# Causal mask by a GpSimd selection on the probabilities, and two key subtractions moved to VectorE

**Profiler page.** One profiled execution on the slowest core, in us unless ns is written; L12 is line 12 of the kernel. 1 busy time (PEld: TensorE's weight loads), 2 busy tenths in 40 slices (PEclk: granted clock), 3 DMA queues, 4 the chain that ended last, 5 costly groups with the idle time before them and its releaser, 6 DMA issues. The chain is left out here.

```text
span 1121.1 us, 24147 instructions
## 1 busy us (share of the span) xinstructions
PE 1035.7 (92%) x7880; PEld 481.5 (43%) x7888; DVE 846.2 (75%) x1930; ACT 601.6 (54%) x697; POOL 162.2 (14%) x231
## 2 busy tenths in 40 slices
PE   2679999994699999999999999999999999899998
PEld 1335555552133333333333333333333332688887
DVE  7946666656789988888888888888888870655555
ACT  2414444453056666666666666667666678432222
POOL 7565332232000000000000000000000000410000
PEclk9969999997599999999999999999999999699999
DMA  5454656777432112131121311312112100000000
GB/s 147 140 155 141 233 187 204 237 248 229 156 133 54 36 46 64 38 71 36 42 65 36 69 37 36 71 36 65 42 36 71 36 2 1 1 1 10 10 9 9
DMA packets 54656, 90.83 MB, mean 81 GB/s; under 512 B 7825, under 2 KB 38825, under 8 KB 54225
## 3 DMA queue, kind: packets, MB, share of 16 engines
q1 hardware_dynamic: 54608, 90.21, 28.2%
HBM read 50.46 MB, written 38.13 MB: 79 GB/s over the span
## 5 line engine op out<-in xcount | busy, mean ns | idle before, releaser
L1302 DVE TENSOR_REDUCE x_pmax<-ring 128x1 f32<-128x400 f32 (+1 forms) x1024 | 527.9, 568 | 73.2 <-PE ring L1149 53.0
L1264 ACT ACTIVATE x_probs<-S 128x1024 f32<-128x1024 f32 (+1 forms) x416 | 425.4, 1024 | 230.9 <-PE S L1192 226.8
L1149 PE MATMUL ring<-x_k,x_q 102*128 102x400 bf16 (+1 forms) x1024 | 253.7, 342 | 10.0 <-DMA x_v<-scr_v 9.7
L1169 PE MATMUL U<-x_probs,x_v 128*9 128x256 f32 (+1 forms) x3328 | 257.9, 382 | 0.2
L1192 PE MATMUL S<-x_q,x_k 108*128 108x512 bf16 (+1 forms) x832 | 253.1, 386 | 0.6 <-ACT x_probs L1264 0.2
L1149 PEld LDWEIGHTS ring<-x_k,x_q 102*128 102x128 bf16 x1024 | 100.6, 98 | 146.4 <-DVE x_pmax L1302 27.5
L1192 PEld LDWEIGHTS S<-x_q,x_k 108*128 108x128 bf16 (+1 forms) x832 | 52.7, 99 | 155.5 <-issue 147.1
L1169 PEld LDWEIGHTS U<-x_probs,x_v 128*9 128x9 f32 (+1 forms) x3328 | 49.5, 88 | 129.9 <-issue 125.4
L797 ACT ACTIVATE s_probs<-S 128x1024 f32<-128x1024 f32 x64 | 51.7, 812 | 79.8 <-PE S L737 78.7
L1278 POOL TENSOR_TENSOR x_mparts<-x_nmax,x_zero 128x8 bf16<-128x8 f32 x32 | 6.5, 202 | 606.9 <-DVE x_nmax L1306 606.9
L1512 ACT ACTIVATE e_silu<-S 128x512 f32<-128x512 f32 x64 | 38.3, 598 | 100.6 <-PE S L1447 100.4
(11 more groups left out here) (172 smaller groups left out, 909.4 us busy)
## 6 DMA issues: line engine op xcount, KB each, us to landing
scr_ks<-c_k SPq DMA_DIRECT2D x48, 400.2 KB, 6.3
x_k<-scr_ks SPq DMA_DIRECT2D x32, 600.4 KB
scr_v<-c_v SPq DMA_DIRECT2D x8, 936.0 KB, 7.6
x_v<-scr_v SPq DMA_DIRECT2D x32, 234.0 KB
c_ctx<-in_ctxT SPq DMA_DIRECT2D x8, 800.5 KB, 6.3
e_wd<-scr_ks_self SPq DMA_DIRECT2D x8, 384.0 KB, 4.0
x_q<-scr_qs SPq DMA_DIRECT2D x64, 48.0 KB
scr_qs_self<-x_k SPq DMA_DIRECT2D x10, 256.0 KB, 3.8
```

Source lines behind the costliest of these rows:

```text
L1149: pe.matmul(ring[r][:, 0:CW[c]], qb[g][rows, par, j, qt * P:(qt + 1) * P], kb[g][rows, j, CO[c]:CO[c] + CW[c]], start=True, stop=True)\
L1169: mm = pe.matmul(U[32 * t:32 * t + VW, 0:T], vv[g][0:m, kt, t, :], probs[0:m, (g * KT + kt) % 4, j, par * T:(par + 1) * T], start=(kt == 0 ...
L1264: act.activation(probs[0:m, u % 4, :, :], S[0:m, u % 2, :, :], ACT.Exp)\
L1302: dve.tensor_reduce(pmax[:, par, 2 * j + qt, c:c + 1], ring[r][:, 0:CW[c]], AX.X, ALU.max).then_inc(drained, 1)
```

**Old kernel.**

| what | value |
|---|---|
| median time | 1120.38 us |
| the profiled execution: time, span | 1122.85 us, 1121.1 us |
| PE, DVE, ACT, POOL busy, share of the span | 92%, 75%, 54%, 14% |
| first and last exponential of self-attention start | 77.4 us, 254.2 us |
| PE / DVE / ACT / POOL busy in 186 to 214 us (28 us) | 26.50 / 18.70 / 12.44 / 10.54 us |
| granted clock of PE in that stretch | 1.00 |
| exponentials of self-attention | 64, 51.7 us, 812 ns of one |

**Reference program.**

```python
scores = jnp.einsum('bhqd,bhkd->bhqk', q, k) / jnp.sqrt(8)
causal = jnp.tril(jnp.ones((T, T), dtype=bool))
scores = jnp.where(causal[None, None, :, :], scores, -jnp.inf)
attn = jax.nn.softmax(scores, axis=-1)
out = jnp.einsum('bhqk,bhkd->bhqd', attn, v)
...
K = _split_heads(key @ wk + bk)      # cross-attention: key is the context, 1601 tokens a batch
```

**Patch.** The column pass adds no mask. After each exponential GpSimd sets the probabilities of the key tile's own 128 queries to zero where the key comes after the query, in four blocks of 128 columns, and the values wait for that. The two subtractions of the context keys are issued by VectorE, behind the ring jobs of units 2 and 6, and no longer by GpSimd.

```diff
-    def pool_rest(self, pool, i, b, first):
+    def vector_rest(self, dve, i, b, first):
...
-    def pool_third(self, pool, i, b):
+    def vector_third(self, dve, i, b):
...
                 def values(n, u, s, gn):
-                    pe.wait_ge(exped, n + 1)
+                    pe.wait_ge(cut, n + 1)
...
                         for j in range(2):
-                            pe.matmul(S[:, u % 2, j, 0:2 * w], kb..., qb...,
-                                      start=True, stop=False, skip_group_check=True)
-                            mm = pe.matmul(
-                                S[:, u % 2, j, 0:2 * w].rearrange("p (c q) -> p c q", c=2)[:, :, 0:P],
-                                identb[:], mask[:, 1, 0:2, :], start=False, stop=True,
-                                skip_group_check=True)
+                            mm = pe.matmul(S[:, u % 2, j, 0:2 * w], kb..., qb...,
+                                           start=True, stop=True)
...
+                def cut_keys(n, u):
+                    w = T - (u % 2) * P
+                    part = probs[:, u % 4, :, 0:2 * w].rearrange("p j (c q) -> p j c q", c=2)[:, :, :, 0:P]
+                    pool.wait_ge(exped, n + 1)
+                    pool.sem_inc(seen, 1)
+                    pool.affine_select(out=part, in_=part, pattern=[[0, 2], [0, 2], [1, P]], base=0,
+                                       channel_multiplier=-1, compare_op=ALU.is_ge, fill=0.0)\
+                        .then_inc(cut, 1)
...
                 def batch(b, s, half, first, last):          # GpSimd
-                    context.pool_rest(pool, s, b, first)
                     n = base(b, first)
                     for u in range(SU):
+                        cut_keys(b * SU + u, u)
                         ...
-                    context.pool_third(pool, s, b)
...
                             k += 1                            # VectorE, behind the ring jobs of u
+                        if u == 2:
+                            context.vector_rest(dve, s, b, first)
+                        if u == 6:
+                            context.vector_third(dve, s, b)
                         if u == 6 and not first:
                             dve.wait_ge(drained, done)
                             norm_stats(dve, next_norm, x, b - 1)
```

**Effect.** The kernel now needs 2.9% more time.

The kernel after takes 1154.4 us (median of 4 runs, 1151.77 to 1156.51) against 1121.56 us of the kernel before in the same comparison: ratio 1.0291, 95% interval 1.0262 to 1.0319. It is slower by 2.9%. The profiled executions have spans of 1152.6 and 1121.1 us.

A forecast was written before the change was run, and what follows sets the result against it. In self-attention TensorE looks full, but three units a batch go at VectorE's pace. +1.9 - 0.9 + 0.3 = +1.3 us in seven batches, 9 us, less some 2 us in the last: +7 us, 1127.5 us, range 1117 to 1136.

The forecast's parts named there:

- The delay of the first subtraction: Self-attention's row pass: VectorE stands 1.0 us, works 1.9 us, gaps return 0.8 us; net 1.9 us in each of seven batches.
- The clock: Self-attention, TensorE's stand: the sum put no cost on a clock fall, taking TensorE durations at granted clock 1.00.
- The masks and the selection: Self-attention: missing mask matmuls give back 0.9 us a batch; GpSimd's selection loses 0.3 us of an earlier start.
- The second subtraction "falls where VectorE has idle time": Self-attention, VectorE: the second subtraction, up to 1.9 us, falls in idle time and adds nothing to the sum.
- The first batch: Self-attention's first batch: counted among the seven batches that each lose 1.3 us.
- The last batch: Self-attention's last batch: makes no rows, so it was to gain some 2 us.

**Why the forecast had the direction and not the size.**

The measured outcome is +32.8 us (1121.56 to 1154.4 us); the forecast was +7 us, 1127.5 us, with a range of 1117 to 1136. The main cause: VectorE, in order, stands 1.0 us for ScalarE's cast and then subtracts for 1.8 us in the middle of the pass that makes the next batch's scores by rows, TensorE stands 2.7 us with all three ring banks full, and behind that stand its clock falls to half for some microseconds. With only the subtractions moved to VectorE, and the mask matmuls left in, the kernel took 1149.7 us and the middle ones of self-attention's eight batches 27.3 us, against 27.4 us with the whole change and 23.6 us before. With only the selection in place of the masks, and both subtractions on GpSimd, it took 1128.1 us. So the subtractions make 28.1 of the 32.8 us.

A middle batch of the whole change is 3.82 us longer than before (27.38 in the last four, 23.56 us). Three parts add up to it, each a difference of two kernels in their profiled executions:

| part, us a middle batch | how it was taken | us |
|---|---|---|
| the clock's fall | whole change 27.38, with 24 added matmuls in TensorE's stand 25.94 | 1.44 |
| VectorE's wait for the cast, with what goes with it | 25.94, with the subtraction one unit later 24.80 (its four batches at full clock) | 1.14 |
| the added work, less what the missing masks return | 24.80, before 23.56 | 1.24 |

Point by point:

- **The delay of the first subtraction.** The forecast had VectorE wait 1.0 us for the cast and work 1.9 us, and be late by 1.9 us net after its idle gaps gave some back. The mechanism is confirmed to the row: 1.01 us of wait, 1.83 us of work, and 2.66 us for which TensorE stood. At full clock, with the 24 matmuls added in the stand, the step from the exponential of unit 3 to that of unit 4 (two of the eight units of a batch) took 4.96 us against 2.70 us before, +2.3 us. The term was a little small. The two exponentials before the change:

```profile
225.85 0.60 ACT L797 ACTIVATE s_probs<-S 128x512 f32<-128x512 f32 x1
...
228.55 1.02 ACT L797 ACTIVATE s_probs<-S 128x1024 f32<-128x1024 f32 x1 [2.10 <-PE S L737]
```

- **The clock.** This is the step that failed, the largest one of a middle batch. The sum took every TensorE duration at the granted clock of 1.00 that the rows of before show, and put what a stand of 2.7 us does to it at nothing, without a reason. After the stand the granted clock was 0.57 over 4 us, and 1.4 us went there in each of the last four middle batches, as much as the forecast's whole net loss of 1.3 us a batch. A second measure comes from the change itself: its first middle batch, with the same stand of 2.66 us, kept the clock at 1.00 and took 26.20 us, 1.2 us less than the last four. The Trainium skill says it in "TensorE: Matmul & The Clock Gate", section "What's actually happening": the array's clock is gated by how busy TensorE has been of late, between 1.2 and 2.4 GHz. The runs agree: with the stand filled by useless matmuls the clock stayed at 1.00 in five of the six middle batches, and the last four took 25.94 us instead of 27.38, although TensorE did more.
- **The masks and the selection.** The forecast gave 0.9 us a batch for the missing mask matmuls and took 0.3 us for the selection, a gain of 0.6 us. With the selection alone the four middle batches at full clock took 23.00 us, 0.56 us less than before. That size was right for this half by itself, but not together with the other half: 27.4 us with both and 27.3 us with the subtractions alone, so nothing was left of it. The second subtraction stands where unit 7, the last of the batch, selects. The selection takes 1.7 us there, not 0.64, and TensorE's matmuls with the values stand 0.56 us for it, as much as the gain. That this is where the gain went is argued from these rows; no run moved the second subtraction alone.
- **The second subtraction "falls where VectorE has idle time".** True of VectorE and wrong as a price: VectorE's idle time did take it, but the engine that was held up was GpSimd. The forecast priced a selection at 1.0 us from a GpSimd subtraction's rate; alone it takes 0.64 us, and it did not ask with whom it runs side by side.
- **The first batch.** It went into the sum like the middle ones, at +1.3 us, and grew by 9.4 us. GpSimd was no longer free at its start: its memsets for cross-attention ran until 82.9 us and the first exponentials were there at 77.5 us. With the memsets moved away the first batch took 24.5 instead of 29.9 us, 5.4 us less; the whole time in that run was lower by 2.4 us, within the intervals. The clock has a part in this batch too: granted 0.90 before the change, 0.70 with it, and 0.81 with the memsets moved.
- **The last batch** was forecast to win 2 us, having no rows, and lost 2.8 us. Two selections meet the first subtraction there (2.29 us for the two), TensorE stands 2.09 us for them, and the granted clock over the batch is 0.90. No run was made for it alone, but the kept traces split it: with the matmuls added in the row pass, none of which lie in this batch, TensorE stood the same 2.09 us, the clock stayed at 1.00 and the batch took 16.3 us; with the subtractions alone, where nothing is selected, there was no such stand and it took 15.4 us, against 15.0 before.

Summed up, seven batches at +1.3 us and a last at -2 us made +7 us. Measured in the stage: +9.4, six times +3.9, and +2.8 us, together 35.4 us, of which 3.9 us came back behind it. So the stage was missed by 28 us: 15 in the six middle batches, 8 in the first and 5 in the last. The clock alone does not make that up; the memsets, and the selections that met a subtraction, were missed beside it.

What stays open is why the clock falls in one batch and not in the next. Before the change, with stands of 1.3 us at most, it fell in none of the six middle batches. With a stand of 2.6 to 2.7 us it fell in all six with the subtractions alone and in five of six with the whole change. With the first subtraction two units later and a stand of 1.8 us it fell in four of six. With it one unit later and a stand of 1.2 us, beside waits of up to 1.7 us for a load, it fell in two of six, and with the selection alone, where TensorE's matmuls stood 1.5 us at most in these batches, for a load, also in two of six.

**What to carry to other kernels.**

Moving an instruction to an engine with idle time moves its wait as well: on an in-order engine that feeds another through a short ring, ask first when its input is ready, and put it where that is past. Here issuing one subtraction one unit later was worth 14.6 of the 32.8 us. Price a stand of TensorE with the clock behind it, not only with its own length, and when work changes engine, look at what that engine does at the start of the stage and who runs side by side with it, not at its average share (GpSimd was busy 14% of the span).

**What the runs showed of the hardware.**

A selection of GpSimd over 512 f32 elements a partition takes 0.64 us alone. When it started 0.62 us into a VectorE subtraction of 1601 columns with both inputs in SBUF, it took 1.70 us; when it started 1.16 us into one, 1.16 us. In both cases it ended 0.5 us after the subtraction did (228.13 + 1.83 = 229.96, 228.75 + 1.70 = 230.45; 219.32 + 1.81 = 221.13, 220.48 + 1.16 = 221.64). So GpSimd hardly moved until VectorE was through, and VectorE was not slowed: its subtraction takes 1.83 us beside a selection and 1.83 us in the kernel without selections. With the subtraction two units later it met GpSimd's split of the row maxima instead, and an operation of 32 columns took 1.76 us, not 0.25. The Trainium skill states in "SBUF — State Buffer", section "Who interferes with whom", that a VectorE instruction with two SBUF inputs contends with a GpSimd instruction that reads SBUF, and that the order of issue decides which of them is blocked. These rows agree: GpSimd came second in each, and waited. Beside VectorE's work on PSUM banks it still took 0.64 us (213.81, beside an addition that reads a ring bank).

Matmuls that do nothing useful shortened a batch by 1.4 us (27.38 to 25.94 us) and the kernel by 5.8 us (1154.4 to 1148.6 us), since they kept the granted clock at 1.00 through a stand of TensorE.
